# Expert products with W1 as the stationary operand, fetched for each tile, in a kernel of attention and routed experts

### What does this kernel compute?

```python
xt = h2.reshape(-1, DIM)                       # h2 = rmsnorm(x, ln2_w), DIM = 128
u = jnp.einsum('td,edf->tef', xt, W1) + b1     # E = 8, 2 * HID = 512
u1, u2 = (u[..., :HID], u[..., HID:])
act = u1 * jax.nn.sigmoid(u2)
y_all = jnp.einsum('teh,ehd->ted', act, W2) + b2
y = jnp.take_along_axis(y_all, top1[:, None, None], axis=1)[:, 0, :]
return x + y.reshape(batch, seq, DIM)          # then a layernorm over all
```

### What was edited?

W1 becomes the stationary operand, in four blocks of 128 columns, and the turned rows move; so the inner values come out with the hidden index on the partitions and need no turn before W2. SyncE loads the 258 KB of the tile's expert (W1 and four columns of bias) with every tile into a ring of eight. The bias enters as a per-partition operand of the sigmoid and of the gating operation; ScalarE and VectorE each take two operations of 128 columns for one of 256. The norm's weights scale the turned rows in ScalarE's copy. The load of all W1, its scaling, the bias product, the two turns and ScalarE's copy of them are gone.

```diff
-BIAS = 2 * HID + D
+BIAS = D
+UP = 2 * HID + 2 * HID // P
+HB = HID // P
...
             sp.wait_ge(probs_used, B * NU + PROBS)
-            sp.dma_start(w_1, W1.rearrange("e p f -> p e f")).then_inc(moe_loaded, 16)
             sp.dma_start(w_2, W2.rearrange("e (k p) d -> p e k d", p=P)).then_inc(moe_loaded, 16)
...
+            def load_both(k, j, it):
+                load(k, j, it)
+                e = sp.value_load(tile_expert[0:1, bass.ds(k, 1)], min_val=0, max_val=E - 1)
+                sp.dma_start(w_1[:, j, :], W1b[bass.ds(e, 1)].squeeze(0)).then_inc(w1_loaded[j], 16)
+            sp.wait_ge(table_ready, 1)
+            over_tiles(sp, load_both)
-            over_tiles(sp, load)
...
-                nc.scalar.activation(sig[:, i, :], PU[i][:, HID:], ACT.Sigmoid).then_inc(sig_ready, 1)
-                if not isinstance(k, int) or k >= 1:
-                    turned(k - 1, (j - 1) % 2)
+                for f in range(HB):
+                    ins = nc.scalar.activation(sig[:, i, P * f:P * f + P], PU[i][:, P * (HB + f):P * (HB + f) + P], ACT.Sigmoid,
+                                               bias=w_1[:, j, 2 * HID + HB + f:2 * HID + HB + f + 1])
+                ins.then_inc(sig_ready, 1)
                 turn_at(k + 2, j % 2)
...
-                nc.scalar.activation(xT[:, i, :], PX[i][:, 0:P], ACT.Copy).then_inc(xT_ready, 1)
-            act.wait_ge(moe_loaded, 16 * 2)
-            nc.scalar.activation(w_1.rearrange("p e f -> p (e f)"), w_1.rearrange("p e f -> p (e f)"), ACT.Copy,
-                                 scale=ln2_col).then_inc(w1_scaled, 1)
+                nc.scalar.activation(xT[:, i, :], PX[i][:, 0:P], ACT.Copy, scale=ln2_col[:]).then_inc(xT_ready, 1)
...
-                need(dve, hid_turned, k - 1)
-                v.tensor_tensor(hid[:, i, :], PU[i][:, 0:HID], sig[:, i, :], ALU.mult).then_inc(hid_ready, 1)
+                need(dve, y_ready, k - 1)
+                for f in range(HB):
+                    span = slice(P * f, P * f + P)
+                    ins = v.scalar_tensor_tensor(hid[:, i, span], PU[i][:, span], w_1[:, j, 2 * HID + f:2 * HID + f + 1], sig[:, i, span],
+                                                 ALU.add, ALU.mult)
+                ins.then_inc(hid_ready, 1)
...
-                mm(PU[j % 2], xT[:, j % 2, :], w_1[:, bass.ds(e, 1), :].squeeze(1), start=True, stop=False)
-                mm(PU[j % 2], ones_bf[:], bias[:, bass.ds(e, 1), 0:2 * HID].squeeze(1), start=False, stop=True).then_inc(up_ready, 1)
+                for f in reversed(range(2 * HB)):
+                    span = slice(P * f, P * f + P)
+                    ins = mm(PU[j % 2][:, span], w_1[:, j, span], xT[:, j % 2, :], start=True, stop=True)
+                ins.then_inc(up_ready, 1)
...
-                    if not peeled or k >= 1:
-                        turn_hidden(k - 1, (j - 1) % RING)
-                    if not peeled and j < 2:
-                        experts[j - 2] = expert(k - 2)
                     if not peeled or k >= 2:
-                        down(k - 2, (j - 2) % RING, experts[j - 2])
+                        down(k - 2, (j - 2) % RING)
                     turn(k + 2, (j + 2) % RING, it + (j + 2) // RING)
```

More of the change, by code:

```diff
@@ L186, in fillings, with block_kernel @@
     return where
-def block_kernel(nc, uT, first_in, second_in, fold_in, turned_in, late_in, W1, b1, W2, b2, out):
+def block_kernel(nc, uT, first_in, second_in, fold_in, turned_in, late_in, W1b, W2, b2, out):
     with ExitStack() as ctx:
@@ L320, in block_kernel @@
         hid = carve[:, 768:1280].rearrange("p (n d) -> p n d", d=HID)
-        hidT = carve[:, 1280:1792].rearrange("p (n d) -> p n d", d=HID)
         z_stats = carve[:, 1792:1792 + 6 * RING].rearrange("p (n x) -> p n x", x=6)
@@ L327, in block_kernel @@
         x_number = x_in[:, :, 2 * D:2 * D + 1]
[L328 to L331, removed]
+        spent = probs[:].rearrange("p n j t -> p (n j t)")
+        w_2 = spent[:, RING * UP:RING * UP + E * HID].rearrange("p (e k d) -> p e k d", e=E, k=HB)
+        w_1 = spent[:, 0:RING * UP].rearrange("p (n f) -> p n f", f=UP)
+        z = spent[:, RING * UP + E * HID:RING * UP + E * HID + RING * D].rearrange("p (n d) -> p n d", d=D)
         z_out = carve[:, 1984:1984 + RING * D].rearrange("p (n d) -> p n d", d=D)
@@ L340, in block_kernel @@
         M = [ctx.enter_context(nc.psum_tensor(f"misc{i}", [P, CH], F32)) for i in range(2)]
-        PX, PU, PH, PY = M, [S2[0][:, i, :] for i in range(2)], [S2[1][:, i, :] for i in range(2)], O
+        PX, PU, PY = M, [S2[0][:, i, :] for i in range(2)], O
         first_loaded = sem("first_loaded")
@@ L357, in block_kernel @@
         moe_loaded = sem("moe_loaded")
-        w1_scaled = sem("w1_scaled")
+        w1_loaded = [sem(f"w1_loaded{i}") for i in range(RING)]
         zeroed = sem("zeroed")
@@ L402, in block_kernel @@
         hid_ready = sem("hid_ready")
-        hid_turned = sem("hid_turned")
-        hidT_ready = sem("hidT_ready")
         y_ready = sem("y_ready")
@@ L441, in over_tiles @@
                     step(it * RING + j, j, it)
-        LATE_DMAS = 3
+        LATE_DMAS = 2
         block = ctx.enter_context(nc.Block())
@@ L506, in _ @@
                 load_u(0, c)
-            for dst, src in ((late, late_in), (bias_in[:, 0:2 * HID], b1), (bias_in[:, 2 * HID:], b2)):
+            for dst, src in ((late, late_in), (bias_in, b2)):
                 sp.dma_start(dst[:], src).then_inc(late_loaded, 16)
@@ L744, in _ @@
             over_tiles(act, tile_step)
-            turned(TILES - 1, (TILES - 1) % 2)
         @block.vector
@@ L810, in late_constants @@
                 dve.wait_ge(late_loaded, 16 * LATE_DMAS)
-                link(v.tensor_tensor(bias_in[:, 2 * HID:], bias_in[:, 2 * HID:], bo_b[0:E, :], ALU.subtract))
+                link(v.tensor_tensor(bias_in[:], bias_in[:], bo_b[0:E, :], ALU.subtract))
                 link(v.tensor_copy(bias_split[:, 0, :], bias_in[:]))
@@ L1037, in _, with gated @@
             v.tensor_copy(tile_expert[:], exp_f[:]).then_inc(table_ready, 1)
-            def gated(k, i):
+            def gated(k, j):
+                i = j % 2
                 dve.wait_ge(sig_ready, k + 1)
-                need(dve, hid_turned, k - 1)
-                v.tensor_tensor(hid[:, i, :], PU[i][:, 0:HID], sig[:, i, :], ALU.mult).then_inc(hid_ready, 1)
+                need(dve, y_ready, k - 1)
[4 more added lines that the diff above has]
+                ins.then_inc(hid_ready, 1)
             def result(k, j, it):
@@ L1116, in tile_step @@
                 if not first or k < TILES:
-                    gated(k, j % 2)
+                    gated(k, j)
                 some(2)
@@ L1284, in turn, with up, down @@
                 nc.tensor.transpose(PX[j % 2][:, 0:P], x_in[:, j, 0:D], idm[:]).then_inc(x_turned, 1)
-            def up(k, j, e):
+            def up(k, j, it):
                 pe.wait_ge(xT_ready, k + 1)
+                pe.wait_ge(w1_loaded[j], it * 16 + 16)
                 need(pe, hid_ready, k - 1)
-                mm(PU[j % 2], xT[:, j % 2, :], w_1[:, bass.ds(e, 1), :].squeeze(1), start=True, stop=False)
-                mm(PU[j % 2], ones_bf[:], bias[:, bass.ds(e, 1), 0:2 * HID].squeeze(1), start=False, stop=True).then_inc(up_ready, 1)
-            def turn_hidden(k, j):
-                pe.wait_ge(hid_ready, k + 1)
[L1294 to L1300, removed]
+                for f in reversed(range(2 * HB)):
+                    span = slice(P * f, P * f + P)
+                    ins = mm(PU[j % 2][:, span], w_1[:, j, span], xT[:, j % 2, :], start=True, stop=True)
+                ins.then_inc(up_ready, 1)
+            def down(k, j):
+                pe.wait_ge(hid_ready, k + 1)
                 need(pe, z_ready, k - 1)
+                e = expert(k)
                 y = PY[j % 2][:, 0:D]
-                for f in range(2):
-                    mm(y, hidT[:, j % 2, P * f:P * f + P], w_2[:, bass.ds(e, 1), f, :].squeeze(1), start=f == 0, stop=False)
-                mm(y, ones_bf[:], bias[:, bass.ds(e, 1), 2 * HID:].squeeze(1), start=False, stop=True).then_inc(y_ready, 1)
+                for f in range(HB):
+                    mm(y, hid[:, j % 2, P * f:P * f + P], w_2[:, bass.ds(e, 1), f, :].squeeze(1), start=f == 0, stop=False)
+                mm(y, ones_bf[:], bias[:, bass.ds(e, 1), :].squeeze(1), start=False, stop=True).then_inc(y_ready, 1)
             def expert(k):
@@ L1312, in round_of_tiles @@
                 peeled = isinstance(k0, int)
-                experts = {0: expert(k0)}
                 for j in range(RING):
                     k = k0 + j
-                    up(k, j, experts[j])
-                    if j + 1 < RING:
-                        experts[j + 1] = expert(k + 1)
-                    if not peeled or k >= 1:
-                        turn_hidden(k - 1, (j - 1) % RING)
-                    if not peeled and j < 2:
-                        experts[j - 2] = expert(k - 2)
+                    up(k, j, it)
```

(11 more changed lines are left out.)

### What did one profiled run look like?

One profiled execution on the slowest core, in us unless ns is written; L12 is line 12 of the kernel. 1 busy time (PEld: TensorE's weight loads), 2 busy tenths in 40 slices (PEclk: granted clock), 3 DMA queues, 4 the chain that ended last, 5 costly groups with the idle time before them and its releaser, 6 DMA issues. The chain is left out here.

```text
span 595.9 us, 11646 instructions
## 1 busy us (share of the span) xinstructions
PE 464.7 (78%) x3206; PEld 222.8 (37%) x3213; DVE 374.2 (63%) x1239; ACT 338.2 (57%) x464; POOL 184.4 (31%) x239
## 2 busy tenths in 40 slices
PE   4623786899989879998987998989995149999960
PEld 1412342344335324433533433433332126655540
DVE  7575474768766687865867785531153815767781
ACT  3200654758866676885775786769893224443430
POOL 3000431201363331335341226342115200344354
PEclk9766797989999999998999998779997559999995
DMA  3003121421031202113112102121003542232311
GB/s 115 18 0 104 62 64 64 147 82 51 27 101 60 90 29 79 51 39 112 59 53 70 54 27 80 70 74 36 1 1 104 197 127 56 77 95 80 89 54 35
DMA packets 28253, 40.73 MB, mean 68 GB/s; under 512 B 3176, under 2 KB 15656, under 8 KB 28208
## 3 DMA queue, kind: packets, MB, share of 16 engines
q1 hardware_dynamic: 24144, 32.03, 17.1%
q0 software_dynamic: 2816, 6.89, 3.5%
q10 hardware_dynamic: 1248, 1.29, 0.7%
HBM read 24.60 MB, written 15.57 MB: 67 GB/s over the span
## 5 line engine op out<-in xcount | busy, mean ns | idle before, releaser
L684 ACT ACTIVATE probs<-scores 128x1024 f32<-128x1024 f32 (+1 forms) x320 | 278.5, 941 | 109.5 <-PE scores L1219 108.1
L1238 PE MATMUL outputs<-probs,v_pad 128*32 128x512 f32 (+3 forms) x1536 | 165.3, 519 | 17.9 <-POOL probs L611 13.9
L1219 PE MATMUL scores<-qT,kT 64*128 64x512 f32 (+3 forms) x768 | 136.7, 417 | 26.6 <-ACT probs L684 15.2
L611 POOL TENSOR_SCALAR_AFFINE_SELECT probs<-probs 128x512 f32<-128x512 f32 x128 | 83.7, 667 | 236.7 <-ACT probs L684 236.5
L1219 PEld LDWEIGHTS scores<-qT,kT 64*128 64x128 f32 x768 | 65.6, 192 | 135.1 <-ACT probs L684 93.5
L649 POOL DMA_INDIRECT out<-oT,number_out x40 | 38.8, 969 | 72.9 <-DVE oT L1086 63.8
L1238 PEld LDWEIGHTS outputs<-probs,v_pad 128*32 128x32 f32 x1536 | 34.5, 111 | 64.5 <-issue 30.0
L980 DVE STREAM_TRANSPOSE oT<-outputs 128x512 f32<-128x512 f32 x32 | 22.5, 707 | 47.2 <-PE outputs L1238 43.9
L1289 PE MATMUL scores<-probs,oT 128*128 x80 | 45.7, 654 | 1.0 <-ACT oT L735 0.5
L583 POOL DMA_INDIRECT xs_rows<-routed,slot x32 | 33.6, 1050 | 16.4 <-DVE slot L937 7.9
L722 ACT ACTIVATE oT<-scores 128x256 f32<-128x256 f32 x40 | 15.4, 384 | 38.2 <-PE scores L1290 32.5
(11 more groups left out here) (180 smaller groups left out, 604.3 us busy)
## 6 DMA issues: line engine op xcount, KB each, us to landing
qT<-q_spill SPq DMA_DIRECT2D x128, 64.0 KB
stage<-xs_rows SPq DMA_DIRECT2D x42, 130.0 KB, 2.0
q_spill<-q_parts SPq DMA_DIRECT2D x16, 256.0 KB, 3.0
kT<-k_spill SPq DMA_DIRECT2D x64, 64.0 KB
stage<-in_uT SPq DMA_DIRECT2D x8, 256.0 KB, 5.0
k_spill<-k_parts SPq DMA_DIRECT2D x32, 64.0 KB
probs<-in_W SPq DMA_DIRECT2D x1, 2048.0 KB, 11.0
xs_rows<-zero_rows SPq DMA_DIRECT2D x1, 1300.0 KB, 12.7
```

Of the source, the lines that this page charges most:

```text
L611: nc.gpsimd.affine_select(out=pr, in_=pr, pattern=[[0, GH], [1, P]], compare_op=ALU.is_ge, fill=0.0, base=0, channel_multiplier=-1).then_i ...
L684: nc.scalar.activation(dst, S2[n % 2][:, :, 0:w], ACT.Exp, scale=float(HD) ** -0.5).then_inc(scores_read, 1)
L1219: ins = mm(S2[n % 2][:, m, at:at + w], kT[rows, g, P * i:P * i + P], qT[rows, pair, g, CH * (c + 1) - w:CH * (c + 1)], start=True, stop=Tr ...
L1238: ins = mm(O[unit["out"] % 2][32 * j:32 * j + 32, CH - w:CH], v_pad[:, i, g, :], probs[:, u % PROBS, j, at:at + w], start=unit["first"], s ...
```

### How fast was the old version?

| what | value |
|---|---|
| time, median of three (lowest, highest) | 599.85 us (595.65, 600.2) |
| profiled execution: its own time, its span | 597.69 us, 595.9 us |
| TensorE, VectorE, ScalarE, GpSimd busy, share of the span | 78%, 63%, 57%, 31% |
| granted TensorE clock, mean over the span | 0.898 of full speed |
| first row tile turned, last W2 product begun | 483.55 us, 576.44 us |
| W1 product, one of two passes, 512 columns (mean) | 654 ns |
| VectorE: gating multiply 128x256 (L1041), residual add 128x128 (L1050) | 424 ns, 281 ns |
| ScalarE: sigmoid 128x256, copy of turned rows 128x128 | 384 ns, 277 ns |
| W1 load, all experts: bytes, issue to landing | 2048 KB, 11.0 us |

### What did the forecast say?

SyncE's issuing was to replace TensorE as the limit: at 2.15 us a tile 38 steps take 81.7 us, 2.7 less, plus about 0.5 us at the end; 3 to 4 us less, 596 us, range 588 to 606.

### What happened to the run time?

The edit cost 1.2% of the run time.

The changed kernel took 605.81 us (median of four, 604.57 to 607.11), the kernel before 599.97 us (595.65 to 600.2) beside it: ratio 1.0115, 95% interval 1.0062 to 1.0168. It is slower by about 1%.

The account below looks back on a forecast made before the run.

Parts of the forecast that it names:

- the mechanism: Expert stage: SyncE, with a second address read and transfer per tile, becomes the limit, hardly faster than TensorE was.
- The second way to a slow outcome: First tiles, fed at SyncE's pace, keep TensorE at its lower entry clock; about 607 us; slower by over 1% 0.17.
- SyncE's term: SyncE's two loads per tile: 2.1 to 2.3 us; at 2.15 us the 38 steps take 81.7 us, 2.7 less.
- The way to the slow side that the prediction named: SyncE takes 2.4 us a tile; 0.2 us on 38 tiles is 7 us, about 607 us; slower by over 1% 0.17.
- Right: TensorE: TensorE per tile: eight W1 passes 0.9 to 1.0 us, bias product and turns (0.43 us) gone, about 1.65 us needed.
- Nearly right: VectorE: VectorE per tile: two gating operations for one add some 0.14 us to 1.63; about 1.8 us, with stalls 1.9 to 2.0.
- Right: the load of all W1: Before the tiles: the W1 load and its scaling lie in the routing's shadow, so leaving them out saves nothing.
- Wrong, and small: the end: End of the expert stage: about 0.5 us goes with the last turn and copy.

### Why was the prediction wrong?

**The main cause.** The change put a second transfer per tile on SyncE's queue whose address SyncE first reads from a table, and a tile then took 2.41 us of SyncE in a usual step (one transfer with its read 1.15 to 1.25 us, two in series). That set the pace: TensorE began a W1 product every 2.43 us, against 2.23 us before. With all 258 KB still fetched, but from fixed addresses without the read of the expert's number, the kernel took 580.7 us against 597.63 us for the kernel before; with the read kept and a quarter of the bytes, 602.61 us; with the read and the fetch put alone into the kernel before, 607.24 us. The read, with the address arithmetic that goes with it, is what tips it: with it the W1 issue began 1.15 us after the row issue, without it 0.38 us after.

**Right: the mechanism.** The forecast was that SyncE's issuing would replace TensorE as the limit, and that the gain on TensorE would be lost there. From 520 to 540 us the chain of waits shows SyncE alone. The bytes are not the cause (all of them fetched without the read: 580.7 us), nor is the new form of the products (without any fetch per tile: 578.88 us, against 597.63 us for the kernel before). The second way to a slow outcome, that the first tiles, fed at SyncE's pace, would keep TensorE at the lower of its two clock levels (1.2 GHz, half of full speed), did not come: TensorE began on the tiles at 481.85 us, the granted clock was 0.55 of full speed from 480 to 490 us and 1.00 from 490 to 500 (0.50 and 0.95 before the change), and the third W1 product was already short (1.17 us for its eight passes against 1.92 for the first two).

**Wrong: the size of SyncE's term.** The prediction set two readings of one load side by side: 1.0 to 1.1 us in the unrolled first eight, and about 1.2 us in the loop (87 us less 35.5 us of waiting, over 42 loads). It put the two loads of a tile at 2.1 to 2.3 us, took 2.15, and so forecast 596 us, 3 to 4 less than before. But the loop holds 32 of the 40 tiles, and twice (87 - 35.5) / 42 is 2.45 us a tile; the W1 products came every 2.43. The lower end was also misread: the 8.01 us of eight loads run from the start of the first issue to the end of the eighth, which is seven intervals and one issue, so 1.1 us each and not 1.0. Twice 1.1 us did hold in the unrolled head, where the W1 issues came 2.23 us apart (480.68 to 496.31 over 7 steps), but in the loop it was 2.47 us (498.84 to 575.26 over 31 steps; usual steps 2.4, single ones up to 2.9). From the second W1 product to the last, 38 steps took 92.7 us (486.64 to 579.35) where 81.7 were forecast: 11.0 us, more than the whole 9.8 us between 596 and the measured 605.81. The way to the slow side that the prediction named had it, 2.4 us a tile and about 607 us; slower by over 1% had a chance of 0.17.

**Right: TensorE.** The W1 product in its new form, eight passes of 128 columns, was put at 0.9 to 1.0 us; after the change they begin 0.99 us before the W2 product that follows (493.42 to 494.41). With the fetch per tile taken away TensorE kept 1.83 us a tile, busy 18.7 of 20 us, about 1.7 us a tile where 1.65 had been forecast.

**Nearly right: VectorE.** It was to need 1.8 us, 1.9 to 2.0 with stalls, if SyncE did not bind. With the fetch left out the pace was 1.83 us, and VectorE was busy 19.0 of 20 us, about 1.74 us a tile. The pair of gating operations takes 0.61 us where 0.42 had stood, 0.19 us more instead of the forecast 0.14.

**Right: the load of all W1.** It was said to lie in the shadow of the routing. The first row transfer was issued 2.45 us after the tables before (481.26 after 478.81) and 2.84 us after (479.56 after 476.72): dropping the load and its scaling brought nothing there. The tables themselves were ready 2.09 us earlier after the change, but that lead was already there when the kernel before issued the load (at 455.63 us; the turn of the last attention outputs began at 455.64 us before, at 453.55 after), so it is not the load's.

**Wrong, and small: the end.** Half a microsecond was to go with the last turn and its copy. From the start of the last W1 product to the start of the last W2 product it took 3.5 us before (572.39 to 575.90) and 4.1 us after (579.35 to 583.42). TensorE now reads the expert's number just ahead of each W2 product, and at the end, with nothing else to issue, the trace shows 0.65 and 0.79 us ahead of the last two in which TensorE waited for no other engine; a read took 0.31 us of that. It cost nothing in all: from the last W1 product to the end of the span were 23.5 us before and after.

### What carries over to other kernels?

A queue that issues transfers is an engine with a busy time of its own, though the profile does not count it: before adding a transfer per step, take its time per step as the loop's length less its waits, over the transfers of the loop, from the steady part and not from an unrolled head. Here a transfer whose address is read from a table cost its queue 1.15 to 1.25 us whatever its size, and two of them in series outlasted the 1.83 us that the compute needed. When a change takes work off the limiting engine and adds it to a queue that waits two fifths of the time, the slack (35.5 us over 42 loads, 0.85 us each) has to be held against the new piece (about 1.2 us).

### What did the runs show of the hardware?

Issuing a transfer held SyncE for 0.33 us both for 66 KB and for 258 KB in 128 rows. With the W1 address fixed in the program its issue took longer, 0.43 us, but with no read ahead of it the two issues of a tile came 0.38 us apart. In that run, at 0.85 of the DMA engines busy and 244 GB/s, the rows' landing rose from 2.0 to 3.2 us and the tiles kept 1.88 us (480.44 to 553.72 us over 39 steps): the ring of eight covered the later landing. It did not cover SyncE's 2.41 us a tile in the changed kernel.
